# Attention in a four-block transformer layer: one pair of score banks, and the softmax divide moved into the next query chunk

## The diff under test

The scores use one bank for each head instead of two (banks 0 and 1). The denominators use banks 6 and 7 in even chunks and 2 and 3 in odd ones, and the buffer of inverse denominators is doubled. The divide of a chunk is recorded not at its end but behind the second scores and exps of the next chunk; that of a pair's last chunk stays at its end. The first scores of a chunk no longer wait for the products of the divide. The norm maxima are computed for both heads with one wait for four banks and one signal behind four matmuls. The two RoPE tables are bfloat16 instead of float32, also as inputs. Some tokens that guard the exp buffers are now recorded in every step instead of only the last.

```diff
@@ -175,8 +175,8 @@
     ang = t[None, :] * inv[:, None]
     cos = np.cos(ang).astype(np.float32)
     sin = np.sin(ang).astype(np.float32)
-    csA = np.empty((128, S), np.float32)
-    csB = np.empty((128, S), np.float32)
+    csA = np.empty((128, S), BF)
+    csB = np.empty((128, S), BF)
     for b in range(4):
         csA[32 * b:32 * b + 32] = cos
         csB[32 * b:32 * b + 32] = (-sin) if (b % 2 == 0) else sin
@@ -374,8 +374,8 @@
         NQ = NQA if a else NQB
         LAG = 2
         if a:
-            csA = ar("csA", (128, S), F32)
-            csB = ar("csB", (128, S), F32)
+            csA = ar("csA", (128, S), BF16)
+            csB = ar("csB", (128, S), BF16)
             mask = ar("maska", (128, 4 * QCA), BF16)
         else:
             mask = ar("maskb", (128, 4 * QCB), BF16)
@@ -396,7 +396,7 @@
         qsq_all = ar("qsq_all", (128, 4 * QCA), BF16)
         ksq_all = ar("ksq_all", (128, 4 * QCA), BF16)
         nsb = ar("nsb", (128, QC), F32)
-        dinv = ar("dinv", (33, 2 * QC), BF16)
+        dinv = ar("dinv", (33, 4 * QC), BF16)
         nacc = ar("nacc", (1, 16), F32)
         nred = ar("nred", (1, 8), F32)
         bias_sb = ar("bias_sb", (128, 2), F32)
@@ -488,25 +488,25 @@
                 qk_done = tk2
             nmt = {}
             for qc in range(NQA):
+                srcs = []
                 for hh in range(2):
-                    src_q = qsq_all[64 * hh:64 * hh + 64, qc * QCA:(qc + 1) * QCA]
-                    src_k = ksq_all[64 * hh:64 * hh + 64, qc * QCA:(qc + 1) * QCA]
-                    bq = 2 * hh
-                    bk = 2 * hh + 1
-                    k.mmw(bq, lambda e, src_q=src_q, hh=hh, bq=bq: e.matmul(
-                        P[bq][0:1, :], sb["ones_bf"][64 * hh:64 * hh + 64, 0:1], src_q,
+                    srcs.append(("q", hh, qsq_all[64 * hh:64 * hh + 64, qc * QCA:(qc + 1) * QCA]))
+                    srcs.append(("k", hh, ksq_all[64 * hh:64 * hh + 64, qc * QCA:(qc + 1) * QCA]))
+                w = []
+                for bi in range(4):
+                    w += k.takepr(bi)
+                k.twait(w + [prev_sq[("q", qc % 2)], prev_sq[("k", qc % 2)]])
+                for bi, (kind, hh, src) in enumerate(srcs):
+                    tn = k.mmw(bi, lambda e, src=src, hh=hh, bi=bi: e.matmul(
+                        P[bi][0:1, :], sb["ones_bf"][64 * hh:64 * hh + 64, 0:1], src,
                         start=True, stop=True, tile_position=(64 * hh, 0)),
-                        waits=[prev_sq[("q", qc % 2)]])
-                    k.mmw(bk, lambda e, src_k=src_k, hh=hh, bk=bk: e.matmul(
-                        P[bk][0:1, :], sb["ones_bf"][64 * hh:64 * hh + 64, 0:1], src_k,
-                        start=True, stop=True, tile_position=(64 * hh, 0)),
-                        waits=[prev_sq[("k", qc % 2)]])
-                    k.prd("v", bq, lambda e, qc=qc, hh=hh, bq=bq: e.tensor_reduce(
-                        nacc[0:1, 8 * hh + qc:8 * hh + qc + 1], P[bq][0:1, :], AX.X, ALU.max))
-                    nmt[(hh, qc)] = k.prd("v", bk, lambda e, qc=qc, hh=hh, bk=bk:
-                                          e.tensor_reduce(
-                        nacc[0:1, 8 * hh + 4 + qc:8 * hh + 5 + qc], P[bk][0:1, :],
-                        AX.X, ALU.max))
+                        nowait=True, noinc=(bi < 3))
+                for bi in range(3):
+                    k.pw[bi] = tn
+                for bi, (kind, hh, src) in enumerate(srcs):
+                    col = 8 * hh + (0 if kind == "q" else 4) + qc
+                    nmt[(hh, qc)] = k.prd("v", bi, lambda e, col=col, bi=bi: e.tensor_reduce(
+                        nacc[0:1, col:col + 1], P[bi][0:1, :], AX.X, ALU.max))
             rr4 = {}
             rprev = nmt[(1, NQA - 1)]
             for hh in range(2):
@@ -551,6 +551,7 @@
 
             econs = {}
             emcons = {}
+            pending_div = [None]
             for qc in range(NQ):
                 q0 = qc * QC
                 if a:
@@ -566,31 +567,30 @@
                 state = {}
                 pv_cnt = [0]
                 d_cnt = [0]
-
-                def emit_s_exp(j):
+                db = (6, 7) if qc % 2 == 0 else (2, 3)
+                dpar = (qc % 2) * 2 * QC
+
+                def emit_s_exp(j, qc=qc, q0=q0, kts=kts, str_lo=str_lo,
+                               pv_lo=pv_lo, pv_hi=pv_hi, state=state):
                     kt = kts[j]
-                    w = []
-                    for hh in range(2):
-                        w += k.takepr(2 * hh + j % 2)
+                    w = k.takepr(0) + k.takepr(1)
                     if j == 0:
-                        w += [qk_done, dv_toks[0], dv_toks[1], tbias]
+                        w += [qk_done, tbias]
                     k.twait(w)
                     smm = []
                     for hh in range(2):
-                        bnk = 2 * hh + j % 2
-                        smm.append(k.mmw(bnk, lambda e, hh=hh, kt=kt, q0=q0, bnk=bnk:
-                                   e.matmul(P[bnk][:, 0:QC],
+                        smm.append(k.mmw(hh, lambda e, hh=hh, kt=kt, q0=q0:
+                                   e.matmul(P[hh][:, 0:QC],
                                             Kh[64 * hh:64 * hh + 64, kt * 128:kt * 128 + 128],
                                             Qh[64 * hh:64 * hh + 64, q0:q0 + QC],
                                             start=True, stop=True),
                                    nowait=True, noinc=(hh == 0)))
-                    k.pw[0 + j % 2] = smm[1]
+                    k.pw[0] = smm[1]
                     for hh in range(2):
-                        bnk = 2 * hh + j % 2
                         sl4 = (hh * 3 + j % 3) * QC
                         eb = ebuf[:, sl4:sl4 + QC]
-                        texp = k.prd("s", bnk, lambda e, bnk=bnk, eb=eb, hh=hh:
-                                     e.activation(eb, P[bnk][:, 0:QC], AF.Exp,
+                        texp = k.prd("s", hh, lambda e, hh=hh, eb=eb:
+                                     e.activation(eb, P[hh][:, 0:QC], AF.Exp,
                                                   bias=bias_sb[:, hh:hh + 1], scale=0.125),
                                      waits=[tbias, econs.get((hh, j % 3))])
                         use_mask = ((a and str_lo <= kt < pv_hi) or (not a))
@@ -614,36 +617,36 @@
                     last_pv = in_pv and pv_cnt[0] == npv - 1
                     w = []
                     if first_d:
-                        w += k.takepr(6) + k.takepr(7)
+                        w += k.takepr(db[0]) + k.takepr(db[1])
                     if first_pv:
-                        w += k.takepr(4) + k.takepr(5)
+                        w += k.takepr(4) + k.takepr(5) + [vt_done]
                     for hh in range(2):
                         texp, tmask, pv_use, eb = state[(j, hh)]
-                        w.append(tmask if not a else texp)
+                        w.append(texp if a else tmask)
                         if in_pv:
                             w.append(tmask)
-                    if first_pv:
-                        w.append(vt_done)
                     k.twait(w)
+                    dmm = None
                     for hh in range(2):
                         texp, tmask, pv_use, eb = state[(j, hh)]
                         d_src = eb if a else pv_use
-                        dmm = k.mmw(6 + hh, lambda e, hh=hh, d_src=d_src,
-                                    st=first_d, sp=last_d:
-                                    e.matmul(P[6 + hh][32 * hh:32 * hh + 1, 0:QC],
+                        dmm = k.mmw(db[hh], lambda e, hh=hh, d_src=d_src,
+                                    st=first_d, sp=last_d, db=db:
+                                    e.matmul(P[db[hh]][32 * hh:32 * hh + 1, 0:QC],
                                              sb["ones_bf"][:, 0:1], d_src,
                                              start=st, stop=sp,
                                              tile_position=(0, 32 * hh)),
                                     start=first_d, stop=last_d, nowait=True,
                                     noinc=(hh == 0))
-                    if last_d:
-                        k.pw[6] = dmm
                         if a:
                             econs[(hh, j % 3)] = dmm
                         else:
                             econs[(hh, j % 3)] = tmask
+                    if last_d:
+                        k.pw[db[0]] = dmm
                     d_cnt[0] += 1
                     if in_pv:
+                        pvmm = None
                         for hh in range(2):
                             texp, tmask, pv_use, eb = state[(j, hh)]
                             pvmm = k.mmw(4 + hh, lambda e, hh=hh, kt=kt, pv_use=pv_use,
@@ -654,48 +657,65 @@
                                                   tile_position=(0, 64 * hh)),
                                          start=first_pv, stop=last_pv, nowait=True,
```

(84 more changed lines are left out.)

## What the kernel has to compute

```python
x = x + attn_a(layernorm(x), ...)   # 16 heads of 64, RoPE; softmax over all keys, causal mask after it
x = x + ffn(layernorm(x), ...)      # shared expert + 16 routed experts, top 4
x = x + attn_b(layernorm(x), ...)   # 16 heads of 64, causal sliding window of 256
x = x + ffn(layernorm(x), ...)

def attn_a(x, w_q, w_k, w_v, w_o):
    q, k, v = heads(x @ w_q.T), heads(x @ w_k.T), heads(x @ w_v.T)
    q, k = rope(q), rope(k)
    coefs = softmax(einsum('bqhd,bkhd->bhqk', q, k) / sqrt(64), axis=-1)
    coefs = where(tril, coefs, 0.0)
    return einsum('bhqk,bkhd->bqhd', coefs, v).reshape(B, S, H) @ w_o.T

def attn_b(x, Wq, Wk, Wv, Wo):
    scores = einsum('bhqd,bhkd->bhqk', Q, K) / sqrt(64) + mask   # 0 <= i - j <= 256
    return (softmax(scores) @ V).reshape(B, T, H) @ Wo.T
```

## The kernel as it stood

| | |
|---|---|
| time, median of 3 runs | 6046.09 us (6042.83 to 6046.2) |
| profiled execution | 6058.16 us; span of the slowest core 6056.2 us |
| PE / PEld busy | 3891.9 us (64%) / 1602.5 us (26%) |
| DVE busy | 2105.8 us (35%) |
| ACT busy | 1263.0 us (21%) |
| exp of the scores (L593) | 1504 instructions, 791.1 us |
| reciprocals (L674) | 96 instructions, 218.8 us |

### Its profile

How to read it: one execution, slowest core, us unless ns; L and a number is a source line. 1 busy time by engine, 2 the same in 40 slices (tenths; PEclk the granted TensorE clock), 3 DMA queues, 4 the chain that set the end, 5 groups by cost and what they waited for, 6 DMA issues and landing times.

```text
span 6056.2 us, 55060 instructions; the slowest of 8 cores (6020.9 to 6056.2 us)
## 1 busy us (share of the span) xinstructions
PE 3891.9 (64%) x18222; PEld 1602.5 (26%) x18464; DVE 2105.8 (35%) x3539; ACT 1263.0 (21%) x2310; POOL 10.0 (0%) x23
## 2 busy tenths in 40 slices
PE   0000466666666637888889846555555489898988
PEld 0000222222222213333333312222222134343433
DVE  0001544445444452212111246665665421212121
ACT  0001244554444321010101022222221110101010
POOL 0000000000000000000000000000000000000000
PEclk9999777777788768999999976556657799899999
DMA  9996100000000002333333300000000133333334
GB/s 131 125 111 76 42 9 1 9 9 9 9 3 1 14 9 104 121 128 121 128 122 125 121 36 7 10 6 6 8 1 15 42 113 136 111 133 115 132 116 162
DMA packets 72812, 405.44 MB, mean 67 GB/s; under 512 B 8384, under 2 KB 8768, under 8 KB 43872
## 3 DMA queue, kind: packets, MB, share of 16 engines
q1 hardware_dynamic: 70192, 343.11, 16.0%
q0 software_dynamic: 2352, 58.79, 8.6%
HBM read 452.26 MB, written 67.11 MB: 86 GB/s over the span
## 4 chain that ended last, share of the span: by engine, by line
PE 52%; DVE 20%; another core or an unknown queue 9%; ACT 9%; issue 7%; DMA 3%; DVEq 0%; POOL 0%; ACTq 0%; SPq 0%; POOLq 0%
PE P L915 9%; PE P L922 8%; ACT ebuf L593 7%; PE P L963 7%; PE P L451 6%; PE P L952 4%; DVE dinv L678 4%; DVE dinv L674 3%; PE P L879 3%; PE P L886 3%; PE P L539 3%; DMA sgsu<-sgsu_bf 2%; PE P L582 2%; PE P L711 2%
## 5 line engine op out<-in xcount | busy, mean ns | idle before, releaser
L593 ACT ACTIVATE ebuf<-P,bias_sb 128x512 bf16<-128x512 f32 (+1 forms) x1504 | 791.1, 666 | 857.8 <-PE P L582 857.8
L915 PE MATMUL P<-xn,eg 128*128 128x512 bf16 x2040 | 583.8, 438 | 0.3 <-issue 0.2
L922 PE MATMUL P<-xn,eg 128*128 128x512 bf16 x1972 | 513.4, 399 | 5.2 <-issue 1.1
L929 DVE TENSOR_TENSOR t2b<-silu_t,P 128x512 bf16<-128x512 bf16 x256 | 176.2, 688 | 912.8 <-PE P L922 908.8
L582 PE MATMUL P<-Qh,Kh 64*128 64x512 bf16 (+1 forms) x1504 | 306.9, 416 | 281.9 <-ACT ebuf L593 136.0
L338 PE MATMUL P<-lnbf,ones_bf 128*128 128x512 bf16 x125 | 64.4, 515 | 637.0 <-ACT lnbf L328 621.7
L963 PE MATMUL P<-hh,dw 128*128 128x512 bf16 x2004 | 449.5, 379 | 2.3
L451 PE MATMUL P<-xn,w 128*128 128x512 bf16 x1498 | 364.9, 407 | 56.6 <-DMA w<-aqm_bf 30.4
L927 ACT ACTIVATE silu_t<-P 128x512 bf16<-128x512 f32 x256 | 152.8, 597 | 1133.1 <-PE P L915 1108.4
L682 PE MATMUL P<-dinv,ones_bf 1*128 1x256 bf16 (+1 forms) x96 | 42.1, 438 | 440.3 <-DVE dinv L678 440.3
L674 DVE RECIPROCAL dinv<-P 1x256 bf16<-1x256 f32 (+1 forms) x96 | 218.8, 2279 | 274.7 <-PE P L633 274.7
(11 more groups left out here) (130 smaller groups left out, 3701.5 us busy)
## 6 DMA issues: line engine op xcount, KB each, us to landing
eg<-expgu_bf SPq DMA_DIRECT2D x128, 1024.0 KB, 4.9
sgsu<-sgsu_bf SPq DMA_DIRECT2D x128, 512.0 KB, 3.5
dw<-dwcc_bf SPq DMA_DIRECT2D x64, 1024.0 KB, 7.0
sd<-sd_bf SPq DMA_DIRECT2D x64, 512.0 KB, 4.7
expgu_bf<-expgu POOLq DMA_DIRECT2D x4, 4096.0 KB, 421.5
x<-xin SPq DMA_DIRECT2D x8, 1024.0 KB, 132.0
sgsu_bf<-sgsu POOLq DMA_DIRECT2D x1, 8192.0 KB, 290.0
dwcc_bf<-dwcc POOLq DMA_DIRECT2D x1, 8192.0 KB, 550.9
```

What stands on the lines that cost most here:

```text
L593: e.activation(eb, P[bnk][:, 0:QC], AF.Exp, bias=bias_sb[:, hh:hh + 1], scale=0.125),
L915: e.matmul(P[pp][:], eg_sl[sl][:, (h2 * 8 + ccx) * 128:(h2 * 8 + ccx) * 128 + 128], sb["xn"][:, ccx * S + q0:ccx * S + q0 + QCA], start=(c ...
L922: e.matmul(P[2 + pp][:], eg_sl[sl][:, 2048 + (h2 * 8 + ccx) * 128:2048 + (h2 * 8 + ccx) * 128 + 128], sb["xn"][:, ccx * S + q0:ccx * S + q ...
```

## Measured

The edit cost 6.5% of the run time.

The changed kernel is slower: its time is 1.0649 times that of the kernel before (95% interval 1.0629 to 1.0668), +392 us on 6048 us, the median of ten runs of the kernel before. Predicted were 6410 us, between 6270 and 6510; the median of ten runs is 6447.09 us (the ratio leaves out runs in which the cores of one or both dies ran slower, the median doesn't).

What follows compares the result with a forecast made beforehand. It took attention A's step, paced by ScalarE before, to become a closed loop of scores and exps of 2.05 us. Terms 367 - 95 + 45 + 50 = +367 us gave 6413, say 6410 us, range 6270 to 6510.

Steps and rivals of the forecast that it cites:

- The loop's term: Attention A's inner step: scores wait for both exps, so a step takes 2.05 us, 0.85 us more; 432 steps, +367 us.
- The boundaries' term: Attention A between query chunks: two next-chunk steps run during the reciprocals, the 6.65 us wait stays; 4 us x 24, -95 us.
- Attention B: Chunks of attention B: masks ahead of reciprocals, little overlap, four steps in series; 0.8 us more x 56, +45 us.
- The norm maxima: Maxima once fed bank by bank now wait for all four reductions: 1.0 us x 48, +50 us.
- The sum: Whole kernel: 367 - 95 + 45 + 50 = +367 us, giving 6413 us, say 6410.
- The narrower tables: RoPE tables in bfloat16: nothing changes on the path, as their products read PSUM; no time given.
- The way to be wrong: Denominator and PV matmuls fill the wait for exps, only the boundaries' gain remains: about 5950 us; chance of faster 0.05.

## Afterwards

### Why the prediction was right

Forecast was a slower kernel, at 6410 us, by a closed loop of scores and exps in attention A; measured were 6447.09 us, and the runs show that loop.

**The main cause.** Each head's scores went from two PSUM banks to one, and TensorE waits for the exps of both heads before it writes the next scores. In attention A, ScalarE then no longer has scores lying ready: exps, next scores and next exps follow each other in a closed loop of 2.12 us, where before the exps of a step took 1.17 us back to back. With that part of the change alone the kernel took 1.0889 times the time of before, with all the rest of the change but two banks for each head again 1.0109 times, and with the whole change 1.0649 times. With still one bank for each head, but each head's scores waiting for that head's exp alone, it took 1.0307 times, and A was 154 us shorter than with the whole change. Of the whole change's loss, 311 us lie in attention A and 80 us in attention B; with two banks again A took 1374.2 us, less than the 1400.1 us of before.

**The loop's term** was predicted as 0.85 us more in each of 432 steps, +367 us, from two durations of the kernel before: exp start to next scores 1.41 us, and scores to exp 0.70 us. Their sum, 2.11 us, is the step measured. The prediction then went down to 2.05 us, to allow for some steps at the full TensorE clock, and this was too low. In the trace after, a step at the full clock took 1.91 us, but there were only one or two of these in a pair of heads, at the start of its first chunk; nearly all others took 2.12 us. Between the third and the last exps a chunk lost 11.84 us; the first chunk of a pair, with 16 such steps in a row, lost some 14 us (its 16 pairs of exps took 32.62 us from the first start, 1159.55, to the last end, 1192.17, against 18.62 us before). 24 x 11.84 + 8 x 14 = +396 us.

**The boundaries' term**, for the divide moved into the next chunk, was -95 us, at 4 us each. They gained 4.73 us each, 24 x 4.73 = -114 us: two steps run while VectorE takes the reciprocals, but the third scores stand behind the divide and still wait 4.32 us.

**Attention B** was predicted at 0.8 us more for each of 56 chunks, +45 us. A chunk took 11.25 us instead of 10.39 us, 56 x 0.86 = +48 us. The cause named was masks ahead of the reciprocals on VectorE together with steps in series. The rest of the stage's 80 us is mostly the norm maxima, of which 29 us came back when they were fed bank by bank. One bank for each head, with nothing else changed, made the stage 107 us longer, and two banks again, with the rest of the change, still left 76 of the 80 us, the maxima's among them. But that last kernel has a wait of its own, of the first denominators for the products of the divide. By its rows the second bank saved 0.74 us a chunk and this wait cost 0.66 us, so an estimate of what the single bank costs in B is 56 x 0.74 = 41 us. In the same kernel the reciprocals stand directly behind the masks of the new chunk, and ScalarE idles 4.92 us ahead of the third exps; the order of masks and reciprocals was not tried by itself, so B's loss is in part argued.

**The norm maxima**, whose matmuls now wait for four reductions and signal once, were the term most mis-sized in proportion: +50 us at 1.0 us a group. With the maxima fed bank by bank again the two stages were 63 us shorter. The round trip between groups was 1.07 us and more, and the first group's reductions wait for all four matmuls: in B they start 1.09 us behind the first matmul, before 0.48 us.

**The sum** by these terms is 396 - 114 + 48 + 63 = +393 us, measured +392 us. The loop cost 29 us more than predicted, the maxima 13 us and B's chunks 3 us; the boundaries gave 19 us more back. So part of the closeness is luck: three terms were too small, and the fourth made up for some of it.

**The narrower tables** (RoPE's, bfloat16 instead of float32) left VectorE's products as they were, as predicted: the product of a PSUM tile with the cosine table took 692 ns before and after. The Trainium skill says why ("VectorE: DVE Perf Modes", "The perf-mode tier table"): a two-operand operation with an operand in PSUM runs at the base rate whatever its types. This trace agrees, with 692 ns both times.

**The way to be wrong** that was named, denominator and PV matmuls filling the wait, didn't come about. They do run in it, but they were not the limit: a step took 2.12 us with PV and without.

**How much of it is the clock?** In attention A the granted clock fell from 0.79 to 0.60. By rows, a step costs 2.12 us at the low level and 1.91 us at the full one, so over 432 steps the low clock makes an estimated 432 x 0.21 = 91 us of the stage's 311 us. It goes with the loop: with two banks again it was at 0.78, with the single bank alone, without the divide's move, at 0.59. No run changed the clock by itself, so its share is an estimate for the steps and not shown.

### What to carry to other kernels

Before a second buffer between two engines is given away, add up the round trip from the rows of the kernel before: start of the consumer to release of the producer, and start of the producer to start of the consumer. If the sum is above the consumer's back-to-back time, every step pays the difference, and what the freed buffer buys once in a chunk must outweigh it; here 2.11 us stood against 1.17 us, and 4.7 us were bought for 11.8 us a chunk. Where a buffer must be single, let each half of it wait and signal on its own: here that gave half of the loss back (1.0307 times the time of before instead of 1.0649).

### What the runs showed of the hardware

The clock of TensorE fell in the loop of scores and exps, where its waits for the exps were at most 1.51 us. Timeline after, the start of the first chunk of a pair, right behind the dense V projection:

```profile
1160.96 0.39 PE L583 MATMUL P<-Qh,Kh 64*128 64x512 bf16 x2 [1.51 <-ACT ebuf L593]
...
1161.44 1.27 ACT L593 ACTIVATE ebuf<-P,bias_sb 128x512 bf16<-128x512 f32 x2 [0.63 <-PE P L583]
...
1163.35 1.27 ACT L593 ACTIVATE ebuf<-P,bias_sb 128x512 bf16<-128x512 f32 x2 [0.63 <-PE P L583]
...
1164.76 0.61 PE L583 MATMUL P<-Qh,Kh 64*128 64x512 bf16 x2 [0.62 <-ACT ebuf L593]
```

The two score matmuls went from 0.39 us at the full level (2.4 GHz) to 0.61 us at the low one (1.2 GHz) by the fourth step, and stayed there for the rest of the chunk and the three behind it. A stretch of a later chunk with PV, with the granted clock third from the end:

```profile
1412.76:1433.90 21.14, 15.93 (x58) 3.31 (x58) 4.82 (x11) 12.66 (x20) 0.00 (x0) 0.50 0.00 0
```

The Trainium skill ("TensorE: Matmul & The Clock Gate", "A second HAM failure mode: psum-queue depth-cycling") tells of a kernel in which short, frequent idle times between groups of matmuls made the clock go back and forth; here it went down and stayed down until the pair's last chunk was over. It stayed low even where TensorE hardly waited. In the kernel with one bank in which the scores of each head wait for that head's exp alone, in a stretch of a chunk with PV:

```profile
1185.50:1206.00 20.50, 20.30 (x68) 4.57 (x68) 4.83 (x11) 13.94 (x22) 0.00 (x0) 0.50 0.00 1
```

There TensorE is shown busy for 20.30 of 20.50 us at a granted clock of 0.50 (the ends of matmuls are modelled, so short gaps may hide in this).
